# Joining attention to the layers: the phase between them moved into attention's last steps and the layers' first

**Profile.** How to read it: one execution, slowest core, us unless ns; L and a number is a source line. 1 busy time by engine, 2 the same in 40 slices (tenths; PEclk the granted TensorE clock), 3 DMA queues, 4 the chain that set the end, 5 groups by cost and what they waited for, 6 DMA issues and landing times. The chain is left out here.

```text
span 2223.2 us, 54208 instructions
## 1 busy us (share of the span) xinstructions
PE 2117.8 (95%) x21396; PEld 1306.9 (59%) x21396; DVE 1931.0 (87%) x2616; ACT 1774.5 (80%) x2166; POOL 1151.1 (52%) x507
## 2 busy tenths in 40 slices
PE   7999999994899999999999999999999999999996
PEld 3333333232576666676666666666666666666663
DVE  7899999205999999999999999999999999999984
ACT  2556656873689988999989989989999889898883
POOL 2100000002777766766766776677666667766650
PEclk8999999996899999999999999999999999999998
DMA  5011000011111111111111111111111111111111
GB/s 148 24 33 33 12 7 7 1 62 31 30 40 30 47 50 40 50 30 45 43 49 40 30 58 40 40 40 39 49 49 40 40 30 51 56 36 34 33 36 29
DMA packets 54965, 88.01 MB, mean 40 GB/s; under 512 B 16373, under 2 KB 37683, under 8 KB 54707
## 3 DMA queue, kind: packets, MB, share of 16 engines
q1 hardware_dynamic: 54707, 84.46, 13.6%
HBM read 29.51 MB, written 4.19 MB: 15 GB/s over the span
## 5 line engine op out<-in xcount | busy, mean ns | idle before, releaser
L1026 POOL TENSOR_TENSOR prod_s<-qk_n,tab 128x1024 f32<-128x1024 f32 x192 | 450.4, 2366 | 510.0 <-DVE qk_n L1169 510.0
L1450 PE MATMUL pj<-wqkv_sb,xs 128*128 128x512 f32 x1152 | 573.0, 620 | 16.6 <-ACT xs L1306 11.2
L1116 POOL TENSOR_TENSOR rnorm<-ssum,minus_half 128x32 f32<-128x32 f32 x96 | 521.2, 5429 | 20.0 <-DVE ssum L1163 19.9
L565 ACT ACTIVATE probs<-st 128x1024 f32<-128x1024 f32 (+3 forms) x320 | 273.5, 894 | 151.4 <-PE st L652 81.2
L494 DVE TENSOR_REDUCE mpart<-sc 128x1 f32<-128x512 f32 (+3 forms) x560 | 336.9, 666 | 32.4 <-PE sc L630 15.4
L1450 PEld LDWEIGHTS pj<-wqkv_sb,xs 128*128 128x128 f32 x1152 | 197.9, 191 | 182.0 <-issue 154.7
L1183 DVE TENSOR_TENSOR prod_c<-prod_c,prod_s 128x1024 f32<-128x1024 f32 x192 | 234.8, 1223 | 6.9 <-POOL prod_s L1026 3.7
L1176 DVE TENSOR_TENSOR prod_c<-qk_n,tab 128x1024 f32<-128x1024 f32 x192 | 234.5, 1221 | 3.3
L1157 DVE TENSOR_REDUCE ssum<-squares 128x16 f32<-128x1024 f32 x192 | 224.6, 1210 | 8.8 <-ACT squares L1317 8.8
L1459 PEld LDWEIGHTS tb<-ident,prod_c 128*128 128x128 f32 x1536 | 176.6, 141 | 86.9 <-issue 80.6
L1317 ACT ACTIVATE squares<-pj 128x1024 f32<-128x1024 f32 x192 | 196.6, 1024 | 30.5 <-PE pj L1450 28.2
(11 more groups left out here) (138 smaller groups left out, 3780.4 us busy)
## 6 DMA issues: line engine op xcount, KB each, us to landing
v_odd<-v_even SPq DMA_DIRECT2D x96, 384.0 KB, 3.5
v_odd<-v_even SPq DMA_DIRECT2D x96, 128.0 KB, 3.4
wqkv_sb<-in_L_ffn_Wqkv_dram SPq DMA_DIRECT2D x18, 512.0 KB, 3.9
q_rows<-q_parts SPq DMA_DIRECT2D x48, 96.0 KB
k_rows<-k_parts SPq DMA_DIRECT2D x9, 384.0 KB
wo_sb<-in_L_ffn_Wo_dram SPq DMA_DIRECT2D x6, 512.0 KB, 4.0
rot<-const_rot_dram SPq DMA_DIRECT2D x1, 2048.0 KB, 10.7
w_sb<-in_L_ffn_W_dram SPq DMA_DIRECT2D x6, 341.0 KB
```

The costliest lines, as they stand in the source:

```text
L565: a.activation(probs[n % 2][:, 2 * r:2 * r + 2, off:BANK], st_bank[r][:, :, off:BANK], ACT.Exp, scale=float(DK) ** -0.5).then_inc(exp_done ...
L1026: eng.tensor_tensor(dst[:, :, ::-1, :], src, table.broadcast_to([P, HEADS, 2, DIM_HEAD // 2]), ALU.mult).then_inc(sin_done[p], 1)
L1116: g.tensor_tensor(rnorm[:].rearrange("p k h -> p (k h)"), ssum[:].rearrange("p k h -> p (k h)"), minus_half[:, 0:2 * HEADS], ALU.pow).then ...
L1450: last = pe.matmul(pj[:, r * BANK:(r + 1) * BANK], xs[s][:], wqkv_sb[:, cols], start=True, stop=True)
```

**Old kernel.**

| what | value |
|---|---|
| time, median of 3 runs | 2226.26 us (2224.94 to 2229.13) |
| profiled execution, its own time | 2224.98 us |
| span of its trace | 2223.2 us |
| busy over the span: TensorE, VectorE, ScalarE, GpSimd | 95%, 87%, 80%, 52% |
| VectorE busy from 400 to 440, 440 to 460, 530 to 550 us | 2.32, 0.00, 2.91 us |
| ScalarE busy from 400 to 440, 440 to 460, 530 to 550 us | 35.92, 17.68, 5.93 us |
| TensorE busy from 400 to 440, 510 to 520, 530 to 550 us | 38.76, 0.12, 9.67 us |
| granted TensorE clock, 470 to 490, 520 to 530, 560 to 570 us | 1.00, 0.50, 0.69 |
| GpSimd's power in a slot of the layers (rnorm) | 5.43 us |

**Computes.**

```python
x = x + layernorm(attention(layernorm(x)))     # 16 heads of 8, causal over 2048 rows, then w_proj
y = layernorm(x)
for i in range(6):                             # 6 layers on y
    y = attn_layer(shift(y), Wqkv[i], ...) + y # 16 heads of 64, l2-normed and rotated q, k, windows of 32
    y = ffn_layer(shift(y), ...) + y           # layernorm, 128 -> 2 x 341, gelu gate, 341 -> 128
x = x + layernorm(y)
```

**Modification.** The second phase is gone. Its work is written once as a set of functions (`joining`) and placed twice: for the first three groups of four tiles in attention's last steps, after all maxima are taken, in seven stations for each group, 11 steps apart; for the last group in the first two slots of the layers. The copies that ScalarE made are made by VectorE there. The layers' first loads are issued in the middle of attention; scales and output weights are loaded at the start of the layers. In attention's front, the second and third part of the queries are made by GpSimd instead of VectorE, and the values' products stand between the first score tiles instead of ahead of them. The last block's maximum may be turned one block earlier. The diff, cut:

```diff
+        def joining(name, sb, sem, first, heads_of, raw, back, att, turned_rows, o_rows, o_t, rows_of):
+
+            rden = sb(f"{name}_rden", [P, 4, HEADS1])
+            (raw_full, r_made, raw_free, back_full, back_free, a_full, a_normed, x1_made, y_rows, t_full, y_turned) = (
+                sem(f"{name}_{x}") for x in ("raw_full", "r_made", "raw_free", "back_full", "back_free", "a_full",
+                                             "a_normed", "x1_made", "y_rows", "t_full", "y_turned"))
+            stats1, power1, apply1, _, _ = group_norm(f"{name}_ln1", sb)
+            stats2, power2, apply2, _, _ = group_norm(f"{name}_ln2", sb)
+
+            def heads(t):
+                return raw[t % 2].rearrange("p (h r) -> p h r", r=32)
+
+            def turn_heads(pe, t):
+                n = t // 4 - first
+                if t % 4 >= 2:
+                    pe.wait_ge(raw_free, t - 4 * first - 1)
+                elif n >= 1:
+                    pe.wait_ge(a_normed, n)
+                for q in range(QUADS):
+                    last = pe.transpose(raw[t % 2][:, q * P:(q + 1) * P], heads_of(q, t), ident[:])
+                last.then_inc(raw_full, 1)
+
+            def turn_back(pe, t):
+                n = t // 4 - first
+                pe.wait_ge(raw_free, t - 4 * first + 1)
+                if t % 4 == 0 and n >= 1:
+                    pe.wait_ge(y_turned, n)
+                pe.transpose(back[:, t % 4 * P:(t % 4 + 1) * P], o_rows[t % 4], ident[:]).then_inc(back_full, 1)
+
+            def project_heads(pe, n):
+                pe.wait_ge(back_free, n - first + 1)
+                for k in range(4):
+                    last = pe.matmul(att[:, k * P:(k + 1) * P], o_t[:, k * P:(k + 1) * P], wproj_t[:], start=True, stop=True)
+                last.then_inc(a_full, 1)
+
+            def turn_rows(pe, n):
+                pe.wait_ge(y_rows, n - first + 1)
+                for k in range(4):
+                    last = pe.transpose(turned_rows[:, k * P:(k + 1) * P], rows_of(n)[k], ident[:])
+                last.then_inc(t_full, 1)
+
+            def divide_pair(v, t):
+                for u in (t, t + 1):
+                    v.wait_ge(raw_full, u - 4 * first + 1)
+                    v.reciprocal(rden[:, u % 4, :], heads(u)[:, :, DK]).then_inc(r_made, 1)
+                for u in (t, t + 1):
+                    v.wait_ge(r_made, u - 4 * first + 1)
+                    if u // 4 > first:
+                        v.wait_ge(back_full, u - 4 * first - 3)
+                    v.tensor_tensor(o_rows[u % 4].rearrange("p (h d) -> p h d", h=HEADS1), heads(u)[:, :, 0:DK],
+                                    rden[:, u % 4, :].unsqueeze(2).broadcast_to([P, HEADS1, DK]),
+                                    ALU.mult).then_inc(raw_free, 1)
+
+            def take_back(v, n):
+                v.wait_ge(back_full, 4 * (n - first + 1))
+                if n > first:
+                    v.wait_ge(a_full, n - first)
+                v.tensor_copy(o_t, back).then_inc(back_free, 1)
+
+            def first_norm(v, n):
+                v.wait_ge(a_full, n - first + 1)
+                stats1(v, n - first, tiles_of(att))
+
+            def add_normed(v, n):
+                apply1(v, n - first, rows_of(n), tiles_of(att)).then_inc(a_normed, 1)
+                v.wait_ge(a_normed, n - first + 1)
+                for k in range(4):
+                    last = v.tensor_tensor(xin[:, 4 * n + k, :], xin[:, 4 * n + k, :], rows_of(n)[k], ALU.add)
+                last.then_inc(x1_made, 1)
+                v.wait_ge(x1_made, n - first + 1)
+                stats2(v, n - first, xin_tiles(n))
+
+            def second_rows(v, n):
+                apply2(v, n - first, rows_of(n), xin_tiles(n)).then_inc(y_rows, 1)
+
+            def take_rows(v, n):
+                v.wait_ge(t_full, n - first + 1)
+                return v.tensor_copy(Y[:, 1 + n * BANK:1 + (n + 1) * BANK], turned_rows)
+
+            return (turn_heads, turn_back, project_heads, turn_rows, divide_pair, take_back, first_norm, add_normed,
+                    second_rows, take_rows, power1, power2, y_turned)
...
+            (turn_heads, turn_back, project_heads, turn_rows, divide_pair, take_back, first_norm, add_normed,
+             second_rows, take_rows, join_power1, join_power2, y_turned) = joining(
+                "join", sb, sem1, 0, lambda q, t: o_early[:, q, t * P:(t + 1) * P], [sc_bank[0][:], sc_bank[1][:]],
+                sc_bank[2][:], sc_bank[0][:], sc_bank[2][:], [o_rows[:, k, :] for k in range(4)], o_t[:], yrow_tiles)
...
-                                waiting = turn in made and turn <= b + 1 and max(now, begins) > made[turn] + 700
+                                waiting = turn in made and turn <= max(b + 1, BLOCKS - 1 if b == BLOCKS - 3 else 0) and max(now, begins) > made[turn] + 700
...
                             late = place == 4 and j >= min(2, steps_of(b) - 1)
-                            if turn in made and turn <= b + 1 and turn < BLOCKS:
-                                if late or max(now, begins) > made[turn] + 700:
+                            if turn in made and turn <= max(b + 1, BLOCKS - 1 if b == BLOCKS - 3 else 0) and turn < BLOCKS:
...
+            JOIN_FROM = 2 + max(steps_before(b) + j for places in (unit_places, turn_places) for (b, j, _), it in places.items()
+                                if not isinstance(it, range) or len(it))
+            join_steps = {}
+            for n in range(EARLY):
+                for k, after in enumerate((0, 1, 2, 3, 4, 5, 10)):
+                    join_steps.setdefault(JOIN_FROM + 11 * n + after, []).append((n, k))
...
+                    def load_layers():
+
+                        sp.wait_ge(turn_full, NG + 1)
+                        sp.wait_ge(v_full, NG)
+                        sp.wait_ge(q3_made, NCH)
+                        sp.wait_ge(k3_made, NCH)
+                        for u in range(NQK):
+                            sp.wait_ge(parts_stored[u], 16 * (1 if u % 2 else PARTS))
+                        for p in range(3):
+                            cols = slice(p * INNER, (p + 1) * INNER)
+                            sp.dma_start(wqkv_sb[:, cols], wqkv[0, :, cols]).then_inc(layer_loaded[p], 16)
+                        sp.dma_start(rot[:], rot_tables.rearrange("(n p) (k d) -> p n k d", p=P, k=4)).then_inc(consts_loaded, 16)
+                        sp.dma_start(halo_col[:], halo_factor).then_inc(consts_loaded, 16)
+                        sp.dma_start(wmask_f[:], window_mask).then_inc(consts_loaded, 16)
...
+                        if b == 8:
+                            load_layers()
...
+                    def split_queries(c):
+                        b, r = part[2 * c % NB], rest[0]
+                        g.wait_ge(r1_made, 2 * c + 1)
+                        g.tensor_copy(b[:, 1, :], r[:]).then_inc(q2_made, 1)
+                        g.wait_ge(q2_made, c + 1)
+                        g.tensor_tensor(b[:, 2, :], r[:], b[:, 1, :], ALU.subtract).then_inc(q3_made, 1)
+
+                    for c in range(NCH):
+                        split_queries(c)
...
+                    for n in range(EARLY):
+                        join_power1(g, n)
+                        join_power2(g, n)
...
+                        if u >= 2:
+                            v.wait_ge(*((q3_made, u // 2) if u % 2 == 0 else (k3_made, u // 2)))
                         v.tensor_tensor(r[:], proj[u % 2], b[:, 0, :], ALU.subtract).then_inc(r1_made, 1)
-                        v.wait_ge(r1_made, u + 1)
-                        v.tensor_copy(b[:, 1, :], r[:]).then_inc(p2_made, 1)
-                        v.wait_ge(p2_made, u + 1)
-                        v.tensor_tensor(b[:, 2, :], r[:], b[:, 1, :], ALU.subtract).then_inc(r2_made, 1)
+                        if u % 2 == 1:
+                            v.wait_ge(r1_made, u + 1)
+                            v.tensor_copy(b[:, 1, :], r[:]).then_inc(k2_made, 1)
+                            v.wait_ge(k2_made, u // 2 + 1)
+                            v.tensor_tensor(b[:, 2, :], r[:], b[:, 1, :], ALU.subtract).then_inc(k3_made, 1)
...
+                    v.memset(Y[:, 0:1], 0.0)
+                    for n in range(EARLY):
+                        divide_pair(v, 4 * n)
+                        divide_pair(v, 4 * n + 2)
+                        take_back(v, n)
+                        first_norm(v, n)
+                        add_normed(v, n)
+                        second_rows(v, n)
+                        take_rows(v, n).then_inc(y_turned, 1)
...
+                    def join(n, k):
+                        if k == 0:
+                            if n == 0:
+                                pe.wait_ge(sc_free, len(ALL_UNITS))
+                                pe.wait_ge(m_copied, BLOCKS)
+                            pe.wait_ge(o_free, QUADS * (n + 1))
+                            turn_heads(pe, 4 * n)
+                            turn_heads(pe, 4 * n + 1)
```

(160 more changed lines are left out.)

22 lines of the change are left out of this document (9 added, 13 removed).

**Outcome.** Run time went down by 1.0%.

The changed kernel takes 2203.11 us (median of 4 runs, 2199.44 to 2206.41), the kernel before 2225.6 us on the same chip. The ratio is 0.9898, with a 95% interval from 0.9876 to 0.992. The profiled execution has a span of 2200.7 us against 2223.2.

The account below looks back on a forecast made before the run. The prediction took a phase running alone between attention and the layers as the bound. Its terms, -41.8 + 8 + 2 - 2.5 = -34.3 us, gave 2192 us, range 2180 to 2206.

Parts of the forecast that it names:

- the phase between attention and the layers: Between attention's last output copy and the layers' first copy: 45.6 us without either's work, of which 41.8 us go.
- the front: Start of attention: values' products no longer hold first scores back 3.85 us, VectorE gives work away; 2.5 us gain.
- the tail: Attention's last steps: three groups add about 12 us of TensorE work, a third fits into slack; 8 us added.
- its work for the queries: Start of attention: VectorE gives away 0.43 and 0.69 us for each of four queries.
- The layers' fill: While the layers' pipeline fills: the fourth group runs there, VectorE mostly idle, GpSimd with time left; 2 us added.
- the upper level: While the layers' pipeline fills: TensorE stays at the upper clock level, paying some of the fourth group's cost; no separate size.
- The way to the other side: Attention's last steps: TensorE waits about 2 us at each of 21 stations; 42 us more, about 2237 us; slower 0.05.

**Why the prediction was right, and which of its steps missed.**

The main cause of the outcome is the one that was named: the phase between attention and the layers, in which neither ran, is gone. From attention's last output copy to the layers' first copy it took 46.20 us and takes 3.79 now; 41.8 us had been forecast, 42.41 went. With the move alone, the front as before, the kernel took 2198.88 us against 2223.46 on that chip, ratio 0.9893 (0.9866 to 0.992). The time of 2203.11 us lies in the forecast range, but 11 us above its likeliest value and only 3 us below the end of the range; one of the four runs, at 2206.41, lay outside. Nearly all of the 11 us comes from two terms, the front and the tail.

- **The front: a gain of 2.5 us was forecast, the traces show a loss of 4.8.** This step had the wrong sign. It took the values' products ahead of the scores for a delay of 3.85 us. Part of that was a filled wait: in a kernel with the products between the tiles and the split on VectorE, the first keys arrived at 27.86 us, where the products had TensorE busy until 30.36. So 2.5 us could be won at the first score; but GpSimd needs 0.61 us and 1.16 or more for what VectorE did in 0.43 and 0.69, and the keys came at 29.02. TensorE then idled 2.95 us, and behind this wait, from 29 to 34 us, its granted clock was 0.50 instead of 1.00, and scores and products ran slower. Undoing either part brought the clock from 20 to 40 us back from 0.74 to 0.97 or 0.98 and the first exponential from 49.05 us to 46.0; block 12's output copy came at 391.0 us instead of 393.97, and at 388.69 with both undone. The loss varies: in a second trace with both parts in place (of the kernel without the joined work) the clock was 0.91, and block 12's output copy came 3.06 us later than before, not 4.80. That the clock is the link is read from these figures; it was not changed by itself.
- **Nor did VectorE win the time that its work for the queries took.** Of its casts of the keys' parts, which took 0.43 us, two of four took 1.03 and 1.16 while GpSimd was splitting, and two of the subtractions behind them took 1.52 instead of 0.69. So its last part of the front ended at 29.55 us, only 0.86 earlier than before.
- **The tail: 8 us were forecast, 11.56 came.** The mechanism was right, the size was off. The forecast took 12 us of TensorE work (96 records of the trace; the program has 84 transposes and products for three groups, and a product shows as two records) and let a third of it vanish in slack. Leaving the joined work out shortened the stretch of blocks 13 to 15 from 110.45 us to 100.86, so the work costs 9.6 us: a step takes 2.07 us in the kernel before, 2.10 to 2.20 behind a station of one transpose, 2.54 behind one of five and 3.05 behind a projection. So the slack takes up one transpose and little more. With unused increments in TensorE's stream on top the stretch took 102.48 us, but there the clock was 0.83 instead of 1.00 from 405 to 415 us. The other 1.97 us stay in block 13 without any joined work, and the forecast had no term for them. In block 13 TensorE waits 1.49 us for the last block's maximum, with the joined work and without it, since it now turns this maximum right behind the last score tile; this turning was not undone by itself, so that it costs the 1.97 us is argued.
- **The layers' fill: 2 us were forecast, 3.55 came.** Compared with before, the layers are 3.55 us behind at GpSimd's power of the ninth slot already (139.88 us after the layers' first copy against 136.33). What was not seen is that four additions of 128 by 128, 0.28 us each in attention's tail, took 4.01 us together in the layers' first slots, 2.9 more than at that rate, while GpSimd multiplied. TensorE idled 9.92 us there for the rows at the end of the chain in which they stand, with the clock at 0.66 from 530 to 540 us. So TensorE did not stay at the upper level, as had been hoped; it was granted 0.66 to 0.86 from 510 to 540 us, against 0.56 to 0.69 in the layers' first 35 us before. This is read from the traces and was not tested alone.
- **The way to the other side, TensorE waiting for VectorE at each station,** hardly came: in the tail two of the 21 stations show a wait of TensorE or of its weight load for VectorE, of at most 0.9 us. (Its price of 42 us on top of the 12 adds up to 2238 us, not 2237.)

**What to carry to other kernels.**

A phase that stands alone between two long ones is worth its whole length less what its work costs the engine that binds its new place; count that work in full there, unless a row shows that a step's slack holds a whole station. Before work is moved out of the way of a start, look at what the start really waits for: here the clock from 29 to 34 us was also 1.00 where products filled the wait, and 0.50 and 0.66 in the two traces where they did not and the keys came late. And when an experiment leaves work out, compare stretches of the trace before times: a change in length ahead of a loop can cost more elsewhere than the effect that is sought.

**What the runs showed of the hardware.**

**The place of a loop in TensorE's stream.** With 89 fewer TensorE instructions ahead of a loop of 1957, TensorE stopped where the loop goes back to its start, for up to 1.92 us in the middle of equal products, and the layers took 1708.8 us. With 89 unused increments ahead of the loop and no other edit the stops at its returns were gone, and the layers took 1694.3 us, 14.5 less; the kernel with the joined work, where the loop begins at the same place, took 1692.5. The Trainium skill, Runtime: NRT & Kernel Launch, section Instruction fetch mechanics, says that a taken branch whose target lies outside the sequencer's window makes it fetch the target before it goes on. The trace agrees in so far as the longest stop of TensorE at the first return stands about 1 us behind the start of the loop's first products; that TensorE waited for a fetch is not shown. That the stops depend on where the loop begins, at an unchanged length, is what these two runs add. Which starts are good was not tried.

**VectorE's additions behind GpSimd.** The line of the additions in the changed kernel (count, then shortest, median and longest in ns, first and last start), in attention's tail and in the layers' first slots, and GpSimd's two products at that time:

```profile
L245 DVE TENSOR_TENSOR xin<-xin,yrow x12: 282/284/293, 430.5 to 480.8; 128x128 f32<-128x128 f32 x12
L245 DVE TENSOR_TENSOR xin<-xin,xr x4: 277/768/2427, 530.8 to 534.6; 128x128 f32<-128x128 f32 x4
```

```profile
529.59 4.69 POOL L1073 TENSOR_TENSOR prod_s<-qk_n,tab 128x1024 f32<-128x1024 f32 x2 [2.57 <-DVE qk_n L1229]
```

The four additions together (VectorE), TensorE's wait for the rows made from them, and the window of that wait:

```profile
530.82 4.01 DVE L245 TENSOR_TENSOR xin<-xin,xr 128x128 f32<-128x128 f32 x4
```

```profile
539.98 1.12 PE L216 MATMUL ub<-ident,xr 128*128 128x128 f32 x4 [9.92 <-DVE xr L149]
```

```profile
530.00:540.00 10.00, 0.08 (x2) 0.03 (x1) 9.75 (x24) 2.95 (x5) 6.31 (x4) 0.66 0.00 0
```

The longest addition took 2427 ns, about as long as one of GpSimd's products (2366 ns in the mean of these two). The Trainium skill, SBUF — State Buffer, section SBUF: two separate sides, says that VectorE and GpSimd share a pair of ports under an exclusive lock that is held for a whole instruction, also by a VectorE operation with two SBUF inputs against a GpSimd operation that reads SBUF. The additions have two such inputs, and the 2427 ns agree; a run with GpSimd idle there was not made.
